# An attention and expert kernel: routing picked two chunks back and counted by matmul, rotary tables loaded in the first block, expert tiles placed four steps earlier

### Which function is being tuned?

```python
xn = layernorm(x)                                # no scale, no shift
h = layernorm(xn) * ln_scale + ln_bias
c_q, c_kv = h @ w_down_q.T, h @ w_down_kv.T      # 256 -> 128
q, k, v = heads(c_q @ w_up_q.T), heads(c_kv @ w_up_k.T), heads(c_kv @ w_up_v.T)
q, k = rope(q), rope(k)
attn = softmax(q @ k.T / 8) @ v                  # 2 x 16 heads, 2048 x 2048
attended = attn @ w_out.T + xn

logits = xn @ router_w                           # 16 experts
weight = softmax(top_2(logits))
expert = sum over the two of weight * (silu(gate) * up) @ w_down[e]
out = xn + attended + expert
```

### Which lines change?

- The vector engine picks chunk n - 2 instead of n - 1 in chunk n; the two last are picked behind the loop. `turn2(0)` moves from chunk 5 to chunk 4.
- The running sum over the 32 tiles of tokens is no longer made by five doublings on the vector engine. GpSimd adds the choices of each tile to a table `before`, and one more matmul with ones adds it to the ranks, in the same bank; the slots are worked out from that bank directly.
- The sines are loaded behind the last gate and up weights, the cosines once all logits are there; the transposed chunks `xnT_c` lie in the space of the cosines. The second block loads no tables and waits for none.
- In the second block the first expert tile comes in step 4 instead of 8, the rows and down weights are asked for in step 0 instead of 1, and the stages that drain the last tiles share the last four steps instead of following them. Some buffers are declared elsewhere.

```diff
@@ -80,7 +80,8 @@
                w_qk, w_gu, v_scratch, slot_rows, cT, slots, weights, tile_expert, ident, qk_first,
-               chosen, totals, rank, upto, xn_all, moments1, rstd1, wuv_sb, gu_sb):
+               chosen, upto, xn_all, moments1, rstd1, wuv_sb, gu_sb,
+               cos_t, sin_t, cos_sb, sin_sb, both, before, earlier_sb, all_ones, wdq_sb, wdkv_sb):
...
@@ -92,7 +93,7 @@
         xn2 = [m.sb(f"xn2_{u}", [P, CT, D]) for u in range(2)]
-        xnT_c = [m.sb(f"xnT_c{u}", [P, KD, CH]) for u in range(2)]
+        xnT_c = [cos_sb[:, KD * CH * u:KD * CH * (u + 1)].rearrange("p (k t) -> p k t", k=KD) for u in range(2)]
         hT_c = [m.sb(f"hT_c{u}", [P, KD, CH]) for u in range(2)]
@@ -102,14 +103,10 @@
         logits = m.sb("logits", [P, CT, E])
-        wdq_sb = m.sb("wdq_sb", [P, KD, LATENT])
-        wdkv_sb = m.sb("wdkv_sb", [P, KD, LATENT])
         router_sb = m.sb("router_sb", [P, KD, E])
...
         assert ZEROS * D == SLOT_TILES * E
-        earlier_sb = m.sb("earlier_sb", [P, P])
-        all_ones = m.sb("all_ones", [P, P])
         scale_sb = m.sb("scale_sb", [P, KD])
@@ -196,6 +193,9 @@
                 sp.dma_start(gu_sb[:, experts, :, :], w_gu[:, experts, :, :]).then_inc(ahead_in, 16)
+            sp.dma_start(sin_sb[:, :], sin_t).then_inc(ahead_in, 16)
+            sp.wait_ge(routed, CHUNKS)
+            sp.dma_start(cos_sb[:, :], cos_t).then_inc(ahead_in, 16)
             sp.wait_ge(cleared, 16 * 2 * CHUNKS)
@@ -204,7 +204,7 @@
                 sp.wait_ge(kept_v[half], 16 * CHUNKS)
-            sp.wait_ge(ahead_in, 16 * (CHUNKS + 1))
+            sp.wait_ge(ahead_in, 16 * (CHUNKS + 3))
             sp.wait_ge(scattered, 16 * CHOICES * TILES)
@@ -295,13 +295,9 @@
-                full = [P, TILES, E]
-                source, at, by = totals, 0, 1
-                while by < TILES:
-                    link(nc.vector.tensor_copy(upto[at][:, 0:by, :], source[:, 0:by, :]))
-                    link(nc.vector.tensor_tensor(upto[at][:, by:, :], source[:, by:, :], source[:, 0:TILES - by, :], ALU.add))
-                    source, at, by = upto[at], 1 - at, 2 * by
-                count, picked = source[:, TILES - 1, :], upto[at]
+                dve.wait_ge(counted, 2)
+                count, place = t_bank[1][:, 0:E], t_bank[0][:, :].rearrange("p (t e) -> p t e", e=E)
+                at, picked = upto
                 link(nc.vector.tensor_scalar(tiles_f[:, :], count, float(P - 1), None, ALU.add))
@@ -313,13 +309,9 @@
                 link(nc.vector.tensor_scalar(starts[:, :], starts[:, :], float(P), None, ALU.mult))
-
-
-                link(nc.vector.tensor_tensor(source[:, :, :], source[:, :, :], totals[:, :, :], ALU.subtract))
-                link(nc.vector.tensor_tensor(source[:, :, :], rank[:, :, :], source[:, :, :], ALU.add))
-                link(nc.vector.tensor_tensor(source[:, :, :], source[:, :, :], starts[:, :].unsqueeze(1).broadcast_to(full), ALU.add))
+                link(nc.vector.tensor_tensor(at[:, :, :], place, starts[:, :].unsqueeze(1).broadcast_to([P, TILES, E]), ALU.add))
                 for n in range(CHOICES):
-                    link(nc.vector.tensor_tensor(picked[:, :, :], source[:, :, :], chosen[n][:, :, :], ALU.mult))
+                    link(nc.vector.tensor_tensor(picked[:, :, :], at[:, :, :], chosen[n][:, :, :], ALU.mult))
                     link(nc.vector.tensor_reduce(slots_f[:, n, :], picked[:, :, :], AX.X, ALU.add))
@@ -350,8 +342,8 @@
                     dve.wait_ge(weights_in, 16 * 6)
-                if n > 0:
-                    pick(n - 1)
+                if n > 1:
+                    pick(n - 2)
                 if n == 2:
@@ -362,13 +354,9 @@
                     normalise2(1)
+            pick(CHUNKS - 2)
             scale_and_shift(1)
             pick(CHUNKS - 1)
-            dve.wait_ge(picked_set, PICKS * CHUNKS)
-            dve.wait_ge(counted, 2)
-            flat = "p (t e) -> p t e"
-            link(nc.vector.tensor_copy(rank[:, :, :], t_bank[0][:, :].rearrange(flat, e=E)))
-            link(nc.vector.tensor_copy(totals[:, :, :], t_bank[1][:, :].rearrange(flat, e=E)))
             end = give_slots()
@@ -438,18 +426,32 @@
+            def sum_choices(n):
+
+                pool.wait_ge(picked_set, PICKS * (n + 1))
+                for t in range(CT * n, CT * (n + 1)):
+                    pool.wait_ge(before_set, t + 1)
+                    nc.gpsimd.tensor_tensor(before[:, t + 1, :], before[:, t, :], both[:, t, :], ALU.add).then_inc(before_set, 1)
+
             nc.gpsimd.memset(minus_half[:, :], -0.5).then_inc(consts_set, 1)
...
             nc.gpsimd.memset(all_ones[:, :], 1.0).then_inc(consts_set, 1)
+            nc.gpsimd.memset(before[:, 0, :], 0.0).then_inc(before_set, 1)
             pool.wait_ge(consts_set, 2)
...
                 power1(n)
+            sum_choices(0)
             power2(0, 1)
             power1(4)
+            sum_choices(1)
             power1(5)
+            sum_choices(2)
             power2(1, 2)
             power1(6)
+            sum_choices(3)
             power1(7)
+            for n in range(4, CHUNKS):
+                sum_choices(n)
             pool.wait_ge(slots_set, 1)
@@ -500,9 +502,12 @@
                 pe.wait_ge(picked_set, PICKS * CHUNKS)
-                for n, w in enumerate((earlier_sb, all_ones)):
-                    nc.tensor.matmul(t_bank[n][:, :], w[:, :], both[:, :, :].rearrange("p t e -> p (t e)"), start=True, stop=True
-                                     ).then_inc(counted, 1)
+                flat = "p t e -> p (t e)"
+                nc.tensor.matmul(t_bank[0][:, :], earlier_sb[:, :], both[:, :, :].rearrange(flat), start=True, stop=False)
+                pe.wait_ge(before_set, TILES + 1)
+                nc.tensor.matmul(t_bank[1][:, 0:E], all_ones[:, :], before[:, TILES, :], start=True, stop=True).then_inc(counted, 1)
+                nc.tensor.matmul(t_bank[0][:, :], all_ones[:, :], before[:, 0:TILES, :].rearrange(flat), start=False, stop=True
+                                 ).then_inc(counted, 1)
...
@@ -520,7 +525,7 @@
                     router_logits(n - 1)
-                if n == 5:
+                if n == 4:
                     turn2(0)
@@ -542,12 +547,13 @@
-def phase_experts(nc, w_dn, w_qk, cos_t, sin_t, slot_rows, y_rows, qk_scratch,
+def phase_experts(nc, w_dn, w_qk, cos_sb, sin_sb, slot_rows, y_rows, qk_scratch,
                   cT, tile_expert, ident, qk_first, xn_all, gu_sb, q_first, k_first, q_early, k_early):
...
     STEPS = PAIRS * 8
-    FIRST = 8
-    assert 2 * (STEPS - FIRST) == 3 * SLOT_TILES
+    FIRST = 4
+    DRAIN = 4
+    assert 2 * (STEPS - FIRST - DRAIN) == 3 * SLOT_TILES
     DEEP = 4
@@ -603,14 +606,14 @@
                 return None
-            if s >= STEPS:
-                return SLOT_TILES + s - STEPS
+            if s >= STEPS - DRAIN:
+                return SLOT_TILES + s - (STEPS - DRAIN) if s < STEPS else None
             k, r = divmod(s - FIRST, 3)
...
-            for s in range(STEPS + 3):
+            for s in range(STEPS + 1):
                 step(s, tile_of(s))
@@ -619,8 +622,6 @@
         def _(sp):
-            sp.dma_start(cos_sb[:, :], cos_t).then_inc(tables_in, 16)
-            sp.dma_start(sin_sb[:, :], sin_t).then_inc(tables_in, 16)
...
@@ -631,7 +632,7 @@
             def step(s, f):
-                if s == 1:
+                if s == 0:
                     for n in range(AHEAD):
@@ -660,8 +661,6 @@
             each(step)
-            sp.wait_ge(y_set, SLOT_TILES)
-            sp.dma_start(y_rows.rearrange("(t p) d -> t p d", p=P)[SLOT_TILES - 1], y[(SLOT_TILES - 1) % 2][:, :]).then_inc(y_kept[(SLOT_TILES - 1) % 2], 16)
             for u in range(DEEP):
@@ -775,12 +774,10 @@
                                             ).then_inc(gated_set, 1)
-            dve.wait_ge(tables_in, 32)
             each(step)
...
         def _(pool):
-            pool.wait_ge(tables_in, 32)
             for s in range(STEPS):
@@ -1261,7 +1258,11 @@
             assert H * DH == 2 * CH
-            tables = [lent.enter_context(nc.sbuf_tensor(f"table{n}", [P, TILES, E], F32)) for n in range(6)]
+            tables = [lent.enter_context(nc.sbuf_tensor(f"table{n}", [P, TILES, E], F32)) for n in range(5)]
+            before = lent.enter_context(nc.sbuf_tensor("before", [P, TILES + 1, E], F32))
+            wdq_sb, wdkv_sb = [lent.enter_context(nc.sbuf_tensor(f"{n}_sb", [P, KD, LATENT], F32)) for n in ("wdq", "wdkv")]
+            earlier_sb = lent.enter_context(nc.sbuf_tensor("earlier_sb", [P, P], F32))
+            all_ones = lent.enter_context(nc.sbuf_tensor("all_ones", [P, P], F32))
         q_first = ctx.enter_context(nc.sbuf_tensor("q_first", [P, 2, CH], F32R))
@@ -1271,12 +1272,15 @@
             ident = inner.enter_context(nc.sbuf_tensor("ident", [P, P], F32))
+            cos_sb = inner.enter_context(nc.sbuf_tensor("cos_sb", [P, S], F32))
```

(11 more changed lines are left out.)

### What did one profiled run look like?

One profiled execution on the slowest core, in us unless ns is written; L12 is line 12 of the kernel. 1 busy time (PEld: TensorE's weight loads), 2 busy tenths in 40 slices (PEclk: granted clock), 3 DMA queues, 4 the chain that ended last, 5 costly groups with the idle time before them and its releaser, 6 DMA issues.

```text
span 2966.0 us, 51299 instructions
## 1 busy us (share of the span) xinstructions
PE 2831.3 (95%) x17540; PEld 1587.1 (54%) x17540; DVE 2288.3 (77%) x2626; ACT 1468.7 (50%) x1844; POOL 2396.5 (81%) x1168
## 2 busy tenths in 40 slices
PE   4888899989999999999999999999999999999998
PEld 3434455545555555555555555555555555555554
DVE  5617677777887777888888888778788878888885
ACT  1247677756444444444444444444444444444443
POOL 1364344438999999999999999999899989999996
PEclk9999999989999999999999999999999999999999
DMA  7377666670202020202020202020202020212100
GB/s 280 154 288 258 229 236 236 237 230 19 61 21 61 28 54 28 57 25 63 20 65 19 63 19 64 19 67 22 64 19 63 19 64 19 63 27 57 47 12 24
DMA packets 132615, 251.97 MB, mean 85 GB/s; under 512 B 17145, under 2 KB 71289, under 8 KB 126722
## 3 DMA queue, kind: packets, MB, share of 16 engines
q1 hardware_dynamic: 123906, 221.29, 24.2%
q0 software_dynamic: 6144, 16.79, 1.8%
q10 hardware_dynamic: 2304, 10.49, 0.9%
HBM read 131.05 MB, written 117.44 MB: 84 GB/s over the span
## 4 chain that ended last, share of the span: by engine, by line
PE 76%; ACT 1%; DVE 1%; issue 1%; POOL 0%; ACTq 0%; POOLq 0%
PE s_bank L1007 29%; PE s_bank L988 25%; PE a_bank L972 8%; PE s_bank L994 8%; PE s_bank L1044 4%; PE s_bank L1019 2%; DVE maxes L1105 1%; ACT probs L1080 1%; ACT acc L1086 1%; PE s_bank L1032 0%; POOL sums L1239 0%; DVE acc L1183 0%; DVE acc L1172 0%; DVE s_bank L1126 0%; DVE l_turned L1119 0%
## 5 line engine op out<-in xcount | busy, mean ns | idle before, releaser
L1239 POOL TENSOR_TENSOR sums<-sums,probs 128x1024 f32<-128x1024 f32 x699 | 1769.7, 2532 | 65.9
L1105 DVE TENSOR_REDUCE maxes<-a_bank 128x2 f32<-128x1024 f32 x1024 | 1201.6, 1226 | 140.2 <-PE a_bank L972 139.3
L1080 ACT ACTIVATE probs<-s_bank 128x1024 f32<-128x1024 f32 x1024 | 1050.4, 1027 | 223.2 <-PE s_bank L994 110.9
L1007 PE MATMUL s_bank<-probs,v_sb 128*64 128x512 f32 x4096 | 925.1, 594 | 0.3 <-ACT probs L1080 0.3
L1007 PEld LDWEIGHTS s_bank<-probs,v_sb 128*64 128x64 f32 x4096 | 286.3, 137 | 508.9 <-issue 478.4
L1090 ACT ACTIVATE o_raw<-s_bank 128x512 f32<-128x512 f32 x64 | 38.3, 599 | 1000.3 <-PE s_bank L1007 1000.3
L994 PE MATMUL s_bank<-row_max,ones_row 64*128 64x512 f32 x2048 | 404.1, 389 | 0.0
L787 POOL TENSOR_TENSOR by_sin<-turned,sin_sb 128x512 f32<-128x512 f32 x128 | 162.8, 1272 | 249.2 <-ACT turned L729 234.3
L988 PE MATMUL s_bank<-q_hl,k_second 64*128 64x512 f32 x2304 | 337.3, 397 | 2.0 <-ACT probs L1080 1.9
L988 PE MATMUL s_bank<-q_hl,k_first 64*128 64x512 f32 x2304 | 337.8, 398 | 1.5 <-ACT o_raw L1090 1.4
L988 PEld LDWEIGHTS s_bank<-q_hl,k_second 64*128 64x128 f32 x2304 | 192.4, 184 | 86.7 <-ACT probs L1080 62.6
(11 more groups left out here) (129 smaller groups left out, 2942.9 us busy)
## 6 DMA issues: line engine op xcount, KB each, us to landing
qk_scratch<-hi SPq DMA_DIRECT2D x128, 256.0 KB, 2.2
qk_scratch<-lo SPq DMA_DIRECT2D x128, 256.0 KB, 2.1
q_hl<-qk_scratch SPq DMA_DIRECT2D x192, 128.0 KB, 2.7
v_scratch<-v_half SPq DMA_DIRECT2D x16, 1024.0 KB, 4.2
k_first<-qk_scratch SPq DMA_DIRECT2D x32, 512.0 KB, 8.9
v_sb<-v_scratch SPq DMA_DIRECT2D x64, 256.0 KB, 11.3
k_second<-qk_scratch SPq DMA_DIRECT2D x32, 512.0 KB, 8.8
slot_rows<-zeros ACTq DMA_DIRECT2D x16, 640.0 KB, 5.9
```

Of the source, the lines that this page charges most:

```text
L1007: mm = nc.tensor.matmul(own(c, 0)[DH * u:DH * (u + 1), 0, :], v_sb[w][:, u, s, :], probs[:, 2 * s + u, :], start=(s == 0), stop=(s == KT - 1))
L1080: nc.scalar.activation(probs[:, 2 * s:2 * s + 2, :], own(c, s)[:, :, :], ACT.Exp, scale=SCALE).then_inc(exp_done, 1)
L1105: nc.vector.tensor_reduce(maxes[:, :, s // 4, s % 4:s % 4 + 1], a_bank[s % 2][:, :, :], AX.X, ALU.max).then_inc(max_done, 1)
L1239: nc.gpsimd.tensor_tensor(total[:, :, :], probs[:, 0:2, :] if n == 1 else total[:, :, :], term, ALU.add).then_inc(add_done, 1)
```

### How long did it take before?

| | |
|---|---|
| median of 3 runs | 2958.41 us (2957.82 to 2960.74) |
| the profiled execution | 2967.89 us, its span 2966.0 us |
| PE busy / DVE / ACT / POOL, of the span | 95% / 77% / 50% / 81% |
| mean granted clock of PE | 0.985 of full speed |
| first block | 0 to 210.9 us |
| last rotated step ends / last expert tile ends | 619.4 / 624.5 us |
| attention begins | 626.7 us |
| DMA in 0:20, 20:50, 50:80, 80:110 us | 326, 317, 179, 94 GB/s |
| PE clock in 125:135, 210:300, 300:400, 400:450 us | 0.57, 0.88, 0.93, 1.00 |

### What did the forecast say?

The vector engine, idling for router logits, was taken to pace the first block. Gains of 33 us there, 5 for tables and 4 for the tail sum to 42 us: 2916 us, range 2906 to 2931.

### Faster or slower?

The kernel now needs 1.3% less time.

| | before | after |
|---|---|---|
| median | 2959.57 us (2957.82 to 2961.26, 4 runs) | 2921.78 us (2919.65 to 2923.22, 4 runs) |
| ratio, 95% interval | | 0.9872 [0.9855, 0.9889] |
| profiled execution, its span | 2967.89, 2966.0 us | 2919.65, 2917.5 us |
| vector engine waits for logits, from 14 us to the count | 38.4 us | 6.7 us |
| first scatter | 117.89 us | 78.92 us |

The kernel became 37.8 us faster by the medians, 1.3%. In the profiled executions the first block ends 38.96 us earlier, and the second lasts 6.4 us less (409.47 instead of 415.91 us).

What follows compares the result with a forecast made beforehand.

Steps and rivals of the forecast that it cites:

- The order of picking: First block: picking two chunks back removes 5.29 us logit waits per chunk; last pick near 71 to 74 us, about 27 us gone.
- The counting: First block, after the last pick: copies, five doublings and two 0.7 us passes leave, 7 us less about 1 for longer count.
- Scatters and value projections both shift: End of first block: 64 scatters and the value projections, ending at about the same time, both move by the same 33 us.
- The tables: Start of second block: the multiplication by cosines, held by a table's load until 219.52 us, starts earlier; 5 us gained.
- The expert tiles: Second block: tail overlaps projections; four lone steps fall away, four mixed ones come; about 4 us gained net.
- The danger of contention: First block: zeroing could hold scatters some microseconds; early second block: tables, down weights and stores collide.
- a clock 2% lower: Attention, TensorE-bound for 2,330 us: costs 47 us, ending at 2963 us; slower by over 0.2% given 0.03.

### Why was the prediction right?

**The order of picking is the main cause, 32 of the 38 us.** The prediction put it that the vector engine idled for router logits because they are multiplied behind a transpose that waits for the newest normalisation, and that picking two chunks back takes the wait out. It does: waits fell from 38.4 to 6.7 us in sum, the picking alone made the kernel 31.5 us faster (2934.73 against 2966.27 us), and taken back out of the changed kernel it cost 32.5 us (2954.31 against 2921.78 us). The size was forecast at about 27 us and measured 31.3 at the last pick: the last pick was placed near 71 to 74 us and ended at 68.3. So this term was over 4 us too small. The prediction does not show how it comes from 6 us a chunk to 71 to 74; of eight waits four short ones were left.

**The counting: right mechanism, about the right size.** The prediction took the copies and five doublings, with two short passes, off the vector engine for 7 us, less 1 us for a longer count: 6 us. The work from count to slots fell from 13.95 us (103.64 to 117.59) to 6.69, and the count did not lengthen (3.58 us of waiting instead of 3.96), as GpSimd adds most tiles while the picks still run. With the picks in their old place the second block started 7.2 us earlier than before, and with the old counting put back into the changed kernel it started 5.6 us later. By the start of the second block the parts add up: 32.0 us for the picking alone, 7.2 us for the rest of the first block, 39.0 us together, so next to nothing of them was hidden.

**Scatters and value projections both shift.** The prediction said that the two chains, which end together, move by the same time. First scatter, last scatter and second block came 38.97, 38.34 and 38.96 us earlier. Before, the last scatter ended at 204.7 us and the last values were ready for their store at 203.7, so that moving only the scatters could have gained about 1 us; this was argued from those rows and not run.

**The tables: right.** 5 us were forecast. With the loads put back at the start of the second block, the kernel took 2927.45 instead of 2921.78 us, and that block 5.6 us longer. With the tiles placed as before, too, the block is 4.8 to 7.3 us shorter with the tables moved (408.59 us against 413.35, 415.56 and 415.91 in three traces).

**The expert tiles: this step failed.** The forecast was that four lone steps (a projection and its rotation) fall away, four mixed ones (with an expert tile's work) come, and that about 4 of the 5.1 us of tail are gained net. That leaves about 1 us for the dearer steps, and this price was wrong. In the rows of the kernel with the tiles as before four lone steps take 7.9 us and four of the steady pattern 11.6; in the traces the first 16 steps took 4.7 us longer with the new placing, and all steps 5.6 us, against 4.7 us gained in the tail. With the tiles placed as before the kernel took 2920.85 us, as little as with the change. The tensor engine is busy 372.2 of 409.4 us with the new placing and 373.4 of 408.6 with the old: its idle time in the block moved from the tail to other places and did not get less. The stall of the stores near the start and the clock behind it may add about 1 us to the loss, which was not run by itself: at a granted clock of 0.50 an expert's multiplication takes 3.62 us, at 1.00 it takes 1.88. The Trainium skill, in "TensorE: Matmul & The Clock Gate", "Part 1: The HAM clock gate (the "warmup" mystery)", says that idleness takes this engine to 1.2 GHz and work brings it back to 2.4, with no level between. This trace agrees: its stretches of one state show a granted clock of 1.00 or 0.50, longer ones a mixture, and 3.62 / 1.88 is 1.93, close to the ratio of the two levels.

**The danger of contention did not come true where it was feared.** The first block's transfers rose from 308 to 419 GB/s and the zeroing stores took 11.0 us each instead of 5.9 (median from issue to landing), yet the first scatter waited for the slots: the last zeroing store was issued at 53.2 us and none took over 15.7 us to land, so all had landed by 70 us, and the slots were there at 78.6. Early in the second block a store holds the rotation once for 2.8 us, where it was 2.7 before. The attention did not slow either: it lasts between 2333.8 and 2339.7 us in the eight traces, with no order that follows the changes; a clock 2% lower there, the feared way to a slower kernel, did not come.

**The sum: near, and in part by luck.** Forecast 42 us, measured 37.8 by the medians, and 35.3 to 41.9 us in the three other kernels that hold both changes of the first block. In the traces the picks gave 4 us more than forecast and the counting up to 1 more, the tables came within 1 us, and the tiles gave nothing of their 4: an error of about 5 us one way and one of about 4 the other nearly cancel. The blocks of the two traces differ by 45.4 us (626.83 - 581.43) and the spans by 48.5; 3.1 us of the latter lie in the attention. The traces differ by more than the times because a long execution before (2967.89 us, median 2959.57) was compared with a short one after (2919.65 us, median 2921.78); where the long one lost its 8.3 us was not settled. The kernel before moved between comparisons too (medians 2959.6, 2962.8 and 2966.3 us).

### What carries over to other kernels?

When an engine idles the same few microseconds in each turn of a loop, look at what the other engine does in front of the awaited work: if that itself waits for this turn's product, taking the result one turn later removes the wait whole, and the gain is about the sum of these waits. It shows in full only if every chain behind it starts from it; check that all of them shift. A shorter tail is worth what it saves less what the moved work costs at its new place. Before work is moved within a block whose busiest engine is nearly full, ask whether that engine's idle time in the block gets less: here it was 37 us with the new placing and 35 with the old.

### What did the runs show of the hardware?

In every one of the eight traces the scalar engine waits once, 12.2 to 13.3 us long, for the buffer of a 128 KB store in the second block. In the changed kernel four 128 KB loads of queries and four 512 KB loads of keys were issued just before (from 239.3 us on); the stores of 128 KB issued behind them took 11.5 us to land, where their median is 2.2, and from 250 to 256 us no engine works:

```profile
256.28 0.38 ACT L748 ACTIVATE work<-y_bank 128x256 f32<-128x256 f32 x1 [12.25 <-DMA y_rows<-work]
```

It neither came nor went with the change, and it is about twice the gain of the second block. That the loads delay the store is read from the order of the rows; moving them was not tried.

GpSimd's small additions are short: 0.22 us each (median) for 128x16, 32 of them. For wide operations it is the slower engine: 128x512 products took 1.27 us on it and 0.70 on the vector engine. The Trainium skill ("GPSIMD Engine Reference", introduction) calls the vector engine roughly twice as fast there; this trace gives 1.8 times.
